# A new order for the first stage of an audio tower, with two inverse square roots in one instruction

**Profiler page.** The page is one execution under the profiler, slowest core; times in us unless marked ns, Lnnn a source line. Parts: engine busy times, 40 slices in busy tenths (PEclk is TensorE's granted clock), DMA queues, the critical chain, the costliest instruction groups (busy, mean ns, idle before and its releaser), DMA issues.

```text
span 825.1 us, 17516 instructions
## 1 busy us (share of the span) xinstructions
PE 630.9 (76%) x4777; PEld 576.2 (70%) x4777; DVE 558.9 (68%) x2148; ACT 420.7 (51%) x1014; POOL 520.4 (63%) x572
## 2 busy tenths in 40 slices
PE   2668788888778887888877734399999999999300
PEld 1557587777767777777766533299999999999300
DVE  3355778777787677776766356277777777777365
ACT  1225566667566676567655521155555555555200
POOL 2111035787778877788776777267878777777500
PEclk9979899999999999999999955599999999999755
DMA  4600001111110111110000112323333333332399
GB/s 108 178 19 2 18 20 30 32 41 48 44 38 27 46 47 39 57 37 29 25 22 20 33 32 72 83 76 90 95 94 92 90 90 90 90 95 81 106 366 319
DMA packets 76151, 60.22 MB, mean 73 GB/s; under 512 B 11554, under 2 KB 69684, under 8 KB 76116
## 3 DMA queue, kind: packets, MB, share of 16 engines
q1 hardware_dynamic: 52980, 33.51, 14.9%
q0 software_dynamic: 12416, 21.20, 7.6%
q10 hardware_dynamic: 10720, 5.11, 2.1%
HBM read 32.43 MB, written 27.28 MB: 72 GB/s over the span
## 4 chain that ended last, share of the span: by engine, by line
POOL 37%; issue 19%; DVE 18%; PE 15%; DMA 6%; ACT 3%; SPq 1%; DVEq 1%; POOLq 1%; ACTq 0%
POOL yrows L473 14%; POOL xrows L402 13%; DVE stats L730 4%; DMA fc1T<-yrows 3%; PE psA L1259 3%; PE psB L1259 3%; DVE src L747 3%; PE psC L1270 3%; POOL rstd L390 3%; POOL hkeep L430 2%; POOL rstd_h L390 2%; POOL turns L471 2%; DVE mv L735 2%; DVE stats_h L730 2%; DVE hkeep L875 1%
## 5 line engine op out<-in xcount | busy, mean ns | idle before, releaser
L402 POOL DMA_INDIRECT xrows<-n3x,slot_i x160 | 189.0, 1181 | 49.0 <-issue 47.2
L473 POOL DMA_INDIRECT yrows<-n3x,hidT x164 | 162.6, 991 | 37.8 <-issue 25.8
L660 ACT ACTIVATE n3x<-attn,hidT 128x128 f32<-128x128 f32 x164 | 57.0, 394 | 90.9 <-DVE attn L973 90.9
L990 DVE COPY fc_now<-fc1T 128x512 f32 x164 | 65.4, 440 | 51.5 <-issue 51.4
L390 POOL TENSOR_TENSOR rstd<-mv,neg_half 128x5 f32<-128x5 f32 x48 | 63.4, 1322 | 45.6 <-DVE mv L735 45.2
L1054 PE MATMUL psC<-x1T,w 128*128 128x320 f32 x256 | 88.5, 451 | 0.6 <-ACT x1T L543 0.3
L1259 PE MATMUL psA<-km,fc_now 128*128 128x128 f32 x656 | 88.0, 278 | 0.0
L1259 PE MATMUL psB<-km,fc_now 128*128 128x128 f32 x656 | 87.5, 277 | 0.0
L1270 PE MATMUL psC<-tail,srcT 128*128 128x128 f32 x656 | 86.7, 275 | 0.0
L504 ACT ACTIVATE hidT<-psC,cols 128x320 f32<-128x320 f32 x128 | 64.9, 550 | 40.6 <-PE psC L1054 40.5
L1061 PE MATMUL psC<-w,hidT 128*128 128x128 f32 x640 | 81.9, 275 | 0.0
(11 more groups left out here) (216 smaller groups left out, 1373.6 us busy)
## 6 DMA issues: line engine op xcount, KB each, us to landing
hidT<-xrows SPq DMA_DIRECT2D x164, 65.0 KB
xin<-in_x SPq DMA_DIRECT2D x16, 375.0 KB
hidT<-yrows SPq DMA_DIRECT2D x8, 640.0 KB, 7.8
fc1T<-yrows SPq DMA_DIRECT2D x8, 640.0 KB, 8.6
yrows<-n3x,hidT POOLq DMA_INDIRECT x164
xrows<-n3x,slot_i POOLq DMA_INDIRECT x160, 2.7
out<-src ACTq DMA_DIRECT2D x8, 256.0 KB, 6.9
out<-srcT ACTq DMA_DIRECT2D x8, 256.0 KB, 7.6
```

Of the source, the lines that this page charges most:

```text
L402: pool.indirect_dma_start(xrows[:, :], bass.IndirectOffsetOnAxis(slot_i[0:n, par, k, t:t + 1], 0), n3x[0:n, par, k, t, :], None, compute_o ...
L473: pool.indirect_dma_start(yrows[:, :], bass.IndirectOffsetOnAxis(xj[:, r, v, D + 1:].bitcast(i32), 0), yj[:, r, v, :], None, compute_op=AL ...
L660: last = nc.scalar.activation(yj[:, r, v, :], y_b[:, 1 - q, v, :], ACT.Copy, scale=xj[:, r, v, D:D + 1])
L990: last = nc.vector.tensor_copy(fc1_now[:, q, v, :], fc1T[:, bass.ds(e * (2 * HID), 2 * HID)])
```

**Starting point.**

| measure | value |
|---|---|
| time, median of 3 | 828.49 us |
| profiled execution | 827.28 us |
| its span | 825.1 us |
| PE busy | 630.9 us (76%) |
| DVE busy | 558.9 us (68%) |
| ACT busy | 420.7 us (51%) |
| POOL busy | 520.4 us (63%) |
| in the chain that ended last | POOL 37%, issue 19%, DVE 18%, PE 15% |

**Task.**

```python
h = _L0_tok_ref(x, W, b)            # tau = sigmoid((x[:, -1] @ W.T + b) / 10 - 3); depthwise conv over 128 taps,
                                    # weights tau**k, normalised
h = h + _L0_attn_ref(_layernorm(h), ...)
#   qm, km = elu(q) + 1, elu(k) + 1; kv = sum_s km v; attn = (qm kv) / (qm ksum + eps)
#   x = _ln(src + attn @ Wo + bo, g1, be1); ff = relu(x @ W1 + b1) @ W2 + b2; return _ln(x + ff, g2, be2)
h = h + _L0_ffn_ref(_layernorm(h), ...)
#   router: top 2 of 8 experts per row, softmax of the two logits;
#   expert: fc2(silu(h1) * h2) with h1, h2 = split(fc1(x)), HID = 256
return h
```

**Patch.**

1. Lags: the normalised src, the attention, the feed-forward part, the output of r2's layernorm (n2) and h2, and part of the router's work are done one step later relative to the batch they belong to. The filter, the h moments and the sends keep their lag. The buffers stay as they are.
2. GpSimd's step has a new order. One pow makes the inverse deviations of r2 (batch i-3) and h (batch i) from a shared buffer of 128x10. The one of h2, the one of r1 and the sum h + be2 now stand ahead of the first send.
3. The destination numbers are kept in the row buffer itself and advanced by one in-place sum; before, there were two sums from a separate buffer.
4. The fc1 and fc2 weights' transposes, spread before over the pipeline's last steps with ScalarE and VectorE copying in turn, come after the pipeline, with ScalarE copying all twelve from three PSUM banks.
5. The other engines have these orders in a step after the change (the number is the batch less i):
   - VectorE: src -1, attn -2, taken and odds -5, h2 and its moments -4, r1 moments -2, slots -5, r1 shift -2, n3 -4, filter 0, r2 moments -3, logits and top 2 -4, km -1, chosen -4, h moments 0, kv mask -1, gap -4, qm -1, r2 shift -3
   - TensorE: ffn2 (tiles 2 to 4) -4, n3 transposes -5, kv -2, logits -5, n1 transposes -3, h transposes -1, q -2, ffn1 -3 (in five places), kv sum -2, attn products -2, src transposes -1, attn transposes -2, x transposes 0, output projection -2, prefix sums -5, ffn2 (tiles 0 and 1) -3
   - ScalarE's step is reordered in the same way, and v is read out ahead of k's two functions.

The core of the diff: the buffers, the helpers and all of GpSimd's step, with the ends of ScalarE's.

```diff
-        neg_half = sb("neg_half", 128, NT)
+        neg_half = sb("neg_half", 128, 2 * NT)
...
-        stats_h, mv_h, rstd_h = sb("stats_h", 128, NT, 9), sb("mv_h", 128, NT, 2), sb("rstd_h", 128, NT)
+        mv_2h, rstd_2h = sb("mv_2h", 128, 2 * NT, 2), sb("rstd_2h", 128, 2 * NT)
+        stats_h, mv_h, rstd_h = sb("stats_h", 128, NT, 9), mv_2h[:, NT:, :], rstd_2h[:, NT:]
...
-        stats_2, mv_2, rstd_2, shift_2 = sb("stats_2", 128, NT, 9), sb("mv_2", 128, NT, 2), sb("rstd_2", 128, NT), sb("shift_2", 128, NT)
+        stats_2, mv_2, rstd_2, shift_2 = sb("stats_2", 128, NT, 9), mv_2h[:, 0:NT, :], rstd_2h[:, 0:NT], sb("shift_2", 128, NT)
...
+        def at_most(n, most):
+            return min(n, most) if isinstance(n, int) else n
+        def steady(eng, sem, value):
+            if not isinstance(value, int):
+                value = eng.snap(value)
+            eng.wait_ge(s["consts_ready"], CONSTS)
+            need(eng, sem, value)
...
-            nc.gpsimd.iota(dest[:], pattern=[[1, 2], [256, NT]], base=-2 * T, channel_multiplier=2).then_inc(s["consts_ready"], 1)
-            nc.gpsimd.memset(dest_step[:], 2 * T).then_inc(s["consts_ready"], 1)
+            for par in range(2):
+                nc.gpsimd.iota(n3x[:, par, :, :, D + 1].bitcast(i32), pattern=[[1, 2], [256, NT]], base=2 * T * (par - 2), channel_multiplier=2).then_inc(s["consts_ready"], 1)
+            nc.gpsimd.memset(dest_step[:], 4 * T).then_inc(s["consts_ready"], 1)
...
-                nc.gpsimd.tensor_tensor(rstd[:], mv[:, :, 1], neg_half[:], ALU.pow).then_inc(s[x + "_rstd"], 1)
+                nc.gpsimd.tensor_tensor(rstd[:], mv[:, :, 1], neg_half[:, 0:NT], ALU.pow).then_inc(s[x + "_rstd"], 1)
+            def inv_std_2h(b):
+                new, old = live(b), live(b - 3)
+                if old:
+                    need(pool, s["r2_moments"], b - 2)
+                    need(pool, s["n2_ready"], b - 3)
+                if new:
+                    need(pool, s["h_moments"], b + 1)
+                    need(pool, s["src_ready"], b)
+                lo, hi = 0 if old else NT, 2 * NT if new else NT
+                if lo < hi:
+                    nc.gpsimd.tensor_tensor(rstd_2h[:, lo:hi], mv_2h[:, lo:hi, 1], neg_half[:, lo:hi], ALU.pow).then_inc(s["r2h_rstd"], 1)
...
-                cuts = (3, 3, 7) if isinstance(i, int) and i == B + 2 else (7, 8, 9)
-                if isinstance(i, int) and i == 1:
-                    pool.wait_ge(s["weights_loaded"], WEIGHTS)
+                b = i - 1
+                if live(b):
+                    if isinstance(b, int) and b == 0:
+                        pool.wait_ge(s["weights_loaded"], WEIGHTS)
+                    steady(pool, s["h_kept"], b + 1)
+                    need(pool, s["src_ready"], b + 1)
+                    hb = t3(hkeep[:, bass.ds(b * TP, TP)])
+                    nc.gpsimd.tensor_tensor(hb, hb, bc(be2_bc), ALU.add).then_inc(s["hb_ready"], 1)
+                b = i - 4
+                if live(b):
+                    inv_std(b, mv_3, rstd_3, "h2", s["n3_ready"])
+                b = i - 2
+                if live(b):
+                    inv_std(b, mv_1, rstd_1, "r1", s["n1_ready"])
                 b = i - 5
                 if live(b):
                     need(pool, s["slot_i_ready"], b + 1)
                     need(pool, s["n3_copied"], b + 1)
                     need(pool, s["p2_ready"], b + 1)
-                    need(pool, s["dest_ready"], b)
-                    nc.gpsimd.tensor_tensor(n3x[:, 1 - par, :, :, D + 1].bitcast(i32), dest[:], dest_step[:], ALU.add).then_inc(s["dest_set"], 1)
-                    nc.gpsimd.tensor_tensor(dest[:], dest[:], dest_step[:], ALU.add).then_inc(s["dest_ready"], 1)
-                    pool.wait_ge(s["consts_ready"], CONSTS)
-                    need(pool, s["dest_set"], b + 1)
-                    send(b, 1 - par, 0, cuts[0])
-                b = i - 1
-                if live(b):
-                    pool.wait_ge(s["consts_ready"], CONSTS)
-                    need(pool, s["h_kept"], b + 1)
-                    need(pool, s["src_ready"], b + 1)
-                    hb = t3(hkeep[:, bass.ds(b * TP, TP)])
-                    nc.gpsimd.tensor_tensor(hb, hb, bc(be2_bc), ALU.add).then_inc(s["hb_ready"], 1)
+                    to = n3x[:, 1 - par, :, :, D + 1].bitcast(i32)
+                    nc.gpsimd.tensor_tensor(to, to, dest_step[:], ALU.add).then_inc(s["dest_set"], 1)
+                    steady(pool, s["dest_set"], b + 1)
+                    send(b, 1 - par, 0, 7)
+                b = i
+                inv_std_2h(b)
                 b = i - 5
                 if live(b):
-                    send(b, 1 - par, cuts[0], cuts[1])
-                b = i - 3
-                if live(b):
-                    inv_std(b, mv_2, rstd_2, "r2", s["n2_ready"])
-                b = i - 5
-                if live(b):
-                    send(b, 1 - par, cuts[1], cuts[2])
-                b = i
-                if live(b):
-                    inv_std(b, mv_h, rstd_h, "h", s["src_ready"])
-                b = i - 3
-                if live(b):
+                    send(b, 1 - par, 7, 9)
+                b = i - 3
+                if live(b):
+                    if isinstance(b, int) and b == 0:
+                        pool.wait_ge(s["weights_loaded"], WEIGHTS)
                     need(pool, s["n2_ready"], b + 1)
                     nc.gpsimd.tensor_tensor(t3(n2[:]), t3(n2[:]), bc(g2_bc), ALU.mult).then_inc(s["n2g_ready"], 1)
                 b = i - 5
                 if live(b):
-                    send(b, 1 - par, cuts[2], 10)
-                b = i - 1
-                if live(b):
-                    inv_std(b, mv_1, rstd_1, "r1", s["n1_ready"])
-                b = i - 3
-                if live(b):
-                    inv_std(b, mv_3, rstd_3, "h2", s["n3_ready"])
+                    send(b, 1 - par, 9, 10)
...
-            def evacuate_weights(n):
-                if n % 2 == 0:
-                    act.wait_ge(s["fc_transposed"], n + 1)
-                    nc.scalar.activation(weights_to(n), psB[:, 0, :], ACT.Copy).then_inc(s["fc_even"], 1)
-            pipeline(act, step, evacuate_weights)
+            pipeline(act, step)
+            for n in range(12):
+                act.wait_ge(s["fc_transposed"], n + 1)
+                nc.scalar.activation(weights_to(n), psB[:, n % 3, :], ACT.Copy).then_inc(s["fc_put"], 1)
-            def moments(b, tiles, stats, mv, stats_done, moments_done):
+            def statistics(tiles, stats):
                 for t in range(NT):
                     last = nc.vector.bn_stats(stats[:, t, 0:6], tiles[t])
-                last.then_inc(stats_done, 1)
-                dve.wait_ge(s["consts_ready"], CONSTS)
-                need(dve, stats_done, b + 1)
+                return last
+            def moments(mv, stats):
                 for t in range(NT):
                     last = nc.vector.bn_aggr(mv[:, t, :], stats[:, t, :])
-                last.then_inc(moments_done, 1)
...
```

More of the change, by code:

```diff
@@ L224, in build, with pipeline @@
         FIRST, DEPTH = 6, 5
-        def pipeline(eng, step, drain=None):
+        def pipeline(eng, step):
             for i in range(FIRST):
@@ new lines, in step @@
+                b = i - 3
+                if live(b):
+                    hidden(b, 3)
+                b = i - 4
+                if live(b):
+                    need(act, s["h2_ready"], b)
+                    need(act, s["n2g_ready"], b)
+                    normalise(b, n2, [tile(r2, t) for t in range(NT)], shift_2, rstd_2, "r2", s["n2_ready"])
+                b = i - 3
+                if live(b):
+                    hidden(b, 4)
+                    hidden(b, 5)
+                b = i - 1
@@ new lines, in step @@
+                b = i
+                if live(b):
+                    need(act, s["h_transposed"], b + 1)
+                    nc.scalar.activation(hkeep[:, bass.ds(b * TP, 512)], psA[:, 0, :], ACT.Copy)
+                    nc.scalar.activation(hkeep[:, bass.ds(b * TP + 512, 128)], psA[:, 1, 0:128], ACT.Copy).then_inc(s["h_kept"], 1)
+                b = i - 1
+                if live(b):
+                    if isinstance(b, int) and b == 0:
+                        act.wait_ge(s["folded"], 4)
@@ L560, in step @@
                     nc.scalar.activation(qm[:].rearrange("p (c n) -> p c n", c=2), psB[:, 0:2, 0:HALF], ACT.Exp, bias=cols[:, BQ:BQ + 1]).then_inc(s["q_exp"], 1)
+                b = i - 2
+                if live(b):
+                    hidden(b, 0)
+                b = i - 1
+                if live(b):
+                    if isinstance(b, int) and b == 0:
+                        act.wait_ge(s["folded"], 4)
+                    need(act, s["q_done"], b + 1)
+                    need(act, s["num_done"], b)
                     nc.scalar.activation(rq[:].rearrange("p (c n) -> p c n", c=2), psB[:, 0:2, 0:HALF], ACT.Relu, bias=cols[:, BQ:BQ + 1]).then_inc(s["q_act"], 1)
@@ L802, in step @@
```

(239 more changed lines are left out.)

333 lines of the change are left out of this document (121 added, 212 removed).

**Estimate beforehand.** No engine was taken as full; GpSimd holds the chain, stopping for VectorE ahead of its pows. A loop of 24 to 25 us in place of 26.2, over some 14 steps, was to save 21 us: 807 us, between 793 and 823.

**Outcome.** The kernel now needs 3.3% less time.

The changed kernel takes 800.62 us (median of 4 runs, 799.93 to 801.03), the kernel before 827.76 us (median of 4 runs, 827.03 to 831.99): a ratio of 0.967, with a 95% interval of 0.9633 to 0.9707. It is 27.1 us faster. The forecast was 807 us, between 793 and 823 us.

A forecast was written before the change was run, and what follows sets the result against it.

The forecast's parts named there:

- A step saves 1.2 to 2.2 us: Steady loop: a step of 26.2 us was to fall to 24 to 25 us, saving 1.2 to 2.2 us.
- the 21 us: Whole kernel: gain taken from a range of 17 to 31 us, with some 14 of the 16 steps gaining.
- The loop that was forecast: Joint pow, src 1.7 us, attention through projection 5.5, moments 1.7, r1's pow 1.2, destinations and hand-overs 2, seven sends: 24 to 25.
- A pow of ten columns costs between 1.2 and 2.4 us: GpSimd's joint pow of r2 and h: cost unknown, put at 1.2 to 2.4 us; five columns cost 1.2 us.
- Seven sends take 10.6 us: GpSimd's seven sends ahead of the joint pow: 10.6 us, as read from the kernel before.
- Fill and drain come out even: Pipeline's ends: about even, as weights' transposes leave the last steps' path but the special send cuts go too.
- The way to the other side: VectorE's strict order waits for late projection or filter; step 26.7 us, kernel 836 us; slower by over 1%: chance 0.12.

**Why the prediction came close, and which of its steps failed.**

**The main cause.** The kernel is 27 us faster because the new order of the first stage lets GpSimd, which paces that stage, go from batch to batch sooner: 25.07 us a step in place of 26.22 in the steady loop, 11.6 us over the eleven steps from batch 0's first send to batch 11's, 87.8 us in place of 94.9 from there to the last send, and 6.6 us less to the first send (these last two include some 2 us each by which the traces of the old order differ among themselves). No smaller part explains it. The changed kernel with r2's and h's pows apart still takes 803.6 us. The kernel before with the in-place sum alone takes 827.06 us against 827.07, and with the late weight transposes alone 824.9 us against 826.9. With all instructions of the changed kernel but h's transposes, copy and statistics put back behind the attention, it takes 895.3 us (one run). The lags and the engines' orders came together, and apart from h's path no run takes them apart.

In the loop, GpSimd's own timelines add up to the difference. In the nine steady steps a step's ten sends take 11.1 us in place of 12.2, its pows 4.4 us in place of 5.3, and the destination sums 0.2 in place of 0.5; against that its idle time grows from 5.2 to 6.25 us (the part put down to VectorE from 2.4 to 2.9). That is the 1.15 us measured. The joint pow is 0.3 us of it, since with two pows in its place a step takes 25.4 us.

Nearly all that the sends lose, they lose in two of the ten: the second falls from 1.44 to 0.98 us and the sixth from 1.48 to 1.00 on average, and r1's pow falls from 1.67 to 1.17. In the kernel before these three start while VectorE runs a long instruction with two inputs in SBUF, of 640 or 750 columns (r1's pow beside the sum of h2 at 237.22, which ends at 238.00):

```profile
237.39 1.67 POOL L390 TENSOR_TENSOR rstd<-mv,neg_half 128x5 f32<-128x5 f32 x1 [0.31 <-DVE mv L735]
...
243.46 1.00 DVE L775 SCALAR_TENSOR_TENSOR u<-xs,ntau_k 128x750 f32<-128x750 f32 x1 [0.73 <-ACT xs L526]
...
243.76 1.52 POOL L402 DMA_INDIRECT xrows<-n3x,slot_i  x1 [0.30 <-issue]
...
250.07 0.82 DVE L801 SCALAR_TENSOR_TENSOR qm<-qm,rq 128x640 f32<-128x640 f32 x1
...
250.28 1.48 POOL L402 DMA_INDIRECT xrows<-n3x,slot_i  x1 [0.30 <-issue]
```

In the new order the second send starts with at most 0.17 us of such an instruction left, and the sixth send and r1's pow beside none. The length follows what is left: a second send takes 0.96 us beside none, 1.37 with 0.53 us left, 1.52 with 0.70, and 2.27 with 1.5 (batch 0's in the changed kernel). So some 1.45 us of what GpSimd's instructions lose in a step are overlaps that the new order took away. This is read from the pattern in the traces; no run was made for it, and one send, the sixth of batch 0 in the kernel before, does not follow it (0.99 us with 0.85 left).

**A step saves 1.2 to 2.2 us: mis-sized.** It saved 1.15 us in the steady loop, where the 21 us needed 1.5 us in each of 14 steps. The loop that was forecast, from the joint pow over the attention and its projection to r1's moments and the seven sends, with 24 to 25 us, came to 25.07 us because its errors nearly cancel. The sends took 1.1 us less than was put down, and the other terms together some 0.6 us less. Against that stands a link that the forecast does not name. In the changed kernel the projection is done at 252.5 us on the timeline, and r1's statistics start only at 254.62, behind VectorE's sum for h2 and its moments. That sum takes 3.2 us, because GpSimd adds be2 to another batch's h at the same time. Without GpSimd's sum it takes 0.825 us, a step 23.0 us, and the kernel 778.6 us, with be2 left out. So a link that the forecast did not have in the loop ate 2.1 us a step.

By the Trainium skill, "SBUF — State Buffer", section "Who interferes with whom", a VectorE instruction with two SBUF inputs contends with a GpSimd instruction that reads SBUF. The runs agree, with 3.17 us for VectorE's sum against 0.825 without GpSimd's. In its section "SBUF: two separate sides" the same page of the Trainium skill gives the shared ports to whichever starts first. In the kernel before VectorE's sum of h2 was first (237.22 against 237.39 for r1's pow), and GpSimd's pow was the longer one, as that rule has it. In the changed kernel VectorE's sum was first by the trace's starts too (249.79 against 250.71) and still ended after GpSimd's; here the measurement decides, with the caution that starts on GpSimd are rough.

**A pow of ten columns costs between 1.2 and 2.4 us: held.** It took 2.0 us. Making one pow of two is worth 3 us in all (803.6 against 800.6 us).

**Seven sends take 10.6 us: too much.** They took 9.5 us in the new order, the second and the sixth being shorter.

**Fill and drain come out even: failed.** This is the largest miss. The stretch up to the first send gave 6.6 us and the one from batch 11's first send to the last send 7.1 us, together more than the eleven steps between. Some of both is chance. From batch 11's first send to the last send the kernel before took 94.9 us in its trace, but 92.8 in the traces of two runs whose last steps are the same, against which the new order's 87.8 us are 5 us less. The late weight transposes are a small part of that: alone they took the kernel from 826.9 to 824.9 us, and that stretch to 92.1. The joint pow and h's path have no part in it: with the two pows apart, or with h put back behind the attention, the changed kernel keeps its 87.8 us.

Nearly all of the 5 us lie between the first sends of batches 11 and 13, 41.7 us in place of 46.2 in those two traces and 47.7 in the trace of the kernel before. There GpSimd waits for ScalarE's n2 ahead of the product with g2 in the old order, and not in the new one. Before, then after:

```profile
445.24 1.53 POOL L451 TENSOR_TENSOR n<-n,g_bc 128x640 f32<-128x640 f32 x1 [4.48 <-ACT n L495]
...
466.99 1.53 POOL L451 TENSOR_TENSOR n<-n,g_bc 128x640 f32<-128x640 f32 x1 [1.22 <-ACT n L495]
```

```profile
421.92 1.55 POOL L466 TENSOR_TENSOR n<-n,g_bc 128x640 f32<-128x640 f32 x1
...
443.05 1.54 POOL L466 TENSOR_TENSOR n<-n,g_bc 128x640 f32<-128x640 f32 x1
```

These waits are 5.7 us together in this trace and 4.4 us in each of the two others. Another 1.55 us is a matter of counting: the last batch's sum h + be2 stands ahead of the mark in the new order. Against both, GpSimd waits 0.9 us more for VectorE there, and its pows take 0.6 us more.

The first send comes at 131.75 in place of 138.34, but three traces with the old order in the first steps spread over 3.9 us, and against their mean of 136.6 the gain is 4.8 us. What in the new order brings it stays open. An early h in the first batches is not enough: with h early in batches 1 to 3 of the kernel before, batch 1's pow came 8.5 us sooner and the time did not move (825.6 against 826.9 us). It is needed, though: with h put back behind the attention in every step of the changed kernel, the first send comes at 163.4.

**The way to the other side: did not come.** A late projection or a late filter was to hold VectorE and make a step 26.7 us. In the changed kernel the projection is not waited for; once be2's sum is gone, VectorE waits 0.26 us for it. VectorE's strict order did hold r1's statistics back, but behind the sum of h2, and that cost less than the new order gained.

That the total came out near is in good part luck. Two errors went against each other: 21 us were put on the loop, where 11.6 were found, and nothing on the ends, where 13.7 us were found.

**What to carry to other kernels.**

In a pipeline of engines that each run in order, write down the loop from one instruction of the pacing engine back to itself, with every instruction that must stand between, and ask of each link what runs on the neighbour engine at that moment: here one sum of 0.8 us became 3.2 us. Count the fill and the drain by marks at the end of the pipeline, the first and the last send, not by marks near its start: of a head start of 8.5 us at batch 1, 2.8 us were left at batch 4 and none in the time. And a saved instruction is worth its time only if no gap stands behind it; the second destination sum's 0.2 us were worth nothing.

**What was not expected of the hardware.**

A pow of 128x10 takes 2.0 us where one of 128x5 takes 1.2 us, so a pow has about 0.4 us of its own and 0.16 us for each column, an estimate from these two. VectorE's sum of 128x640 with both operands in SBUF ended 0.7 us after GpSimd's sum, which the trace starts 0.9 us later. In the kernel before it is the other way round: GpSimd's sends and a pow of five columns that start inside such a VectorE instruction are longer, a second send by 0.4 us with 0.53 us of it left (1.37 against 0.96). The sends, all of the same form, last 0.96 to 1.5 us in the loop, and taking a GpSimd sum of 0.2 us out ahead of one made the gap behind it grow from 0.63 to 0.79 us.
